# Order of TensorE's work in a 16-head cross-attention: scores and weighted sums in pairs of steps

## The edit

After the slots of an even step TensorE goes straight on to the slots of the next step; after those of an odd step it issues the weighted sums of the steps three and two before. Every matmul, buffer and wait stays; only TensorE's order changes. The other engines' programs are the same.

```diff
             slots(n, step)
-            if step >= 2:
-                weighted(n, step - 2)
-            elif n:
-                weighted(n - 1, XN_STEPS + step - 2)
+            if step % 2 == 0:
+                continue
+            for there in (step - 3, step - 2):
+                if there >= 0:
+                    weighted(n, there)
+                elif n:
+                    weighted(n - 1, XN_STEPS + there)
     for step in (XN_STEPS - 2, XN_STEPS - 1):
         weighted(XN_N - 1, step)
```

## The computation

```python
def _L1_xattn_ref(query, key, value, Wq, bq, Wk, bk, Wv, bv, Wo, bo):
    NUM_HEADS, HEAD_DIM = 16, 16
    ...
    q = split_heads(query @ Wq.T + bq)      # 4 x 16 x 256 x 16
    k = split_heads(key @ Wk.T + bk)        # 4 x 16 x 4096 x 16
    v = split_heads(value @ Wv.T + bv)
    scores = jnp.einsum('bhqd,bhkd->bhqk', q, k) / np.sqrt(HEAD_DIM)
    weights = jax.nn.softmax(scores, axis=-1)
    out = jnp.einsum('bhqk,bhkd->bhqd', weights, v)
    out = out.transpose(0, 2, 1, 3).reshape(b, -1, D_MODEL)
    return out @ Wo.T + bo
...
x = x + _L1_xattn_ref(_layernorm(x, axis=-1), ctx_1024, ctx_1024, ...)
```

## The kernel as it stood

| quantity | before |
|---|---|
| median of 3 runs | 2045.66 us (2039.83 to 2051.41) |
| the profiled execution: its time, its span | 2051.41 us, 2051.5 us |
| busy: PE, DVE, ACT | 1795.8 us (88%), 1518.3 us (74%), 1205.8 us (59%) |
| `maxima` reductions (DVE, 512) | 621.4 us busy, 42.7 us idle before them |
| exponentials (ACT, 1024) | 552.8 us busy, 71.9 us idle before them |
| matmuls of `exponentials`, `maxima`, `weighted` (PE) | 377.2, 371.8, 328.8 us busy |

### Profiler output for the unedited kernel

The page is one execution under the profiler, slowest core; times in us unless marked ns, Lnnn a source line. Parts: engine busy times, 40 slices in busy tenths (PEclk is TensorE's granted clock), DMA queues, the critical chain, the costliest instruction groups (busy, mean ns, idle before and its releaser), DMA issues. The chain is left out here.

```text
span 2051.5 us, 32916 instructions
## 1 busy us (share of the span) xinstructions
PE 1795.8 (88%) x12549; PEld 1222.8 (60%) x12549; DVE 1518.3 (74%) x1768; ACT 1205.8 (59%) x2132; POOL 234.1 (11%) x243
## 2 busy tenths in 40 slices
PE   7989998878888885799998799999999999996754
PEld 5877785456655663678787455555555555554523
DVE  6546553469988995565655689999998999983565
ACT  1333332587667762443534188888887888892463
POOL 4223301000000000222322000010010000000000
PEclk8999998999999997899999899999999999998977
DMA  9798842147755662121213956557566646510000
GB/s 360 265 326 317 316 160 88 65 163 255 249 203 206 227 242 81 62 68 65 67 44 65 147 129 128 100 112 126 114 106 109 128 98 120 95 26 12 1 0 21
DMA packets 172012, 280.32 MB, mean 137 GB/s; under 512 B 21568, under 2 KB 100672, under 8 KB 164688
## 3 DMA queue, kind: packets, MB, share of 16 engines
q1 hardware_dynamic: 170128, 277.72, 48.2%
q10 hardware_dynamic: 1728, 0.49, 0.2%
HBM read 187.50 MB, written 88.15 MB: 134 GB/s over the span
## 5 line engine op out<-in xcount | busy, mean ns | idle before, releaser
L2193 DVE TENSOR_REDUCE xn_peaks<-psum 128x2 f32<-128x1024 f32 x512 | 621.4, 1224 | 42.7 <-PE psum L2019 34.9
L2148 ACT ACTIVATE moe_mix_transposed<-psum 128x512 f32<-128x512 f32 x1024 | 552.8, 597 | 71.9 <-PE psum L2024 20.7
L2024 PE MATMUL psum<-xn_q_stack,xn_k_words 50*128 50x256 f32 x2048 | 377.2, 307 | 12.8 <-DVE xn_peaks L2193 6.3
L2024 PEld LDWEIGHTS psum<-xn_q_stack,xn_k_words 50*128 50x128 f32 x2048 | 249.8, 186 | 214.5 <-ACT moe_mix_transposed L2148 185.9
L2019 PE MATMUL psum<-xn_k_words,xn_q_stack 50*128 50x512 f32 x1024 | 371.8, 450 | 5.9 <-DMA xn_q_stack<-q_rows 3.8
L2056 PE MATMUL psum<-moe_mix_transposed,xn_v 128*32 128x256 f32 x4096 | 328.8, 393 | 2.0 <-issue 0.3
L2019 PEld LDWEIGHTS psum<-xn_k_words,xn_q_stack 50*128 50x128 f32 x1024 | 185.4, 185 | 14.2 <-DVE xn_peaks L2193 7.4
L1133 DVE TENSOR_TENSOR_SCAN mx_state<-mx_decay,mx_state 128x1024 f32<-128x1024 f32 x64 | 151.5, 2367 | 4.2 <-POOL mx_decay L858 4.2
L321 PE MATMUL psum<-xw_ctx_natural,xw_weights_transposed 128*128 128x256 f32 x512 | 124.8, 389 | 13.3 <-DVE xw_weights_transposed L473 13.1
L2056 PEld LDWEIGHTS psum<-moe_mix_transposed,xn_v 128*32 128x32 f32 x4096 | 81.8, 108 | 73.7 <-issue 8.3
L723 ACT ACTIVATE ctx_k_words<-psum,ctx_bk 128x512 fp32r<-128x512 f32 x128 | 86.6, 684 | 57.0 <-PE psum L153 35.2
(11 more groups left out here) (318 smaller groups left out, 2576.2 us busy)
## 6 DMA issues: line engine op xcount, KB each, us to landing
xn_k_words<-k_words SPq DMA_DIRECT2D x384, 128.0 KB, 6.7
ctx_words<-xw_ctx_transposed_words SPq DMA_DIRECT2D x64, 512.0 KB, 7.1
ctx_chunk_words<-ctx_words SPq DMA_DIRECT2D x64, 512.0 KB, 5.4
k_words<-ctx_k_words SPq DMA_DIRECT2D x128, 256.0 KB, 2.4
v_all<-ctx_v SPq DMA_DIRECT2D x32, 544.0 KB, 3.1
xn_v<-v_all SPq DMA_DIRECT2D x32, 544.0 KB, 4.9
xw_mask<-in_mask_BxSxS_ik SPq DMA_DIRECT2D x8, 2048.0 KB, 7.7
xw_ctx_natural<-in_ctx SPq DMA_DIRECT2D x32, 512.0 KB, 6.4
```

Source lines behind the costliest of these rows:

```text
L2024: return pe.matmul(PS[:, narrow_bank("exp", n, step, a), half * S:(half + 1) * S], K[n % XN_KSLOTS][narrow_rows(a), kt * P:(kt + 1) * P], ...
L2148: act.activation(t["weights"][:, step % 4, a, :, :], bank.rearrange("p (t s) -> p t s", t=2), ACT.Exp, scale=XN_SCALE).then_inc(s.taken, 1)
L2193: dve.tensor_reduce(t["peaks"][:, m % 2, q, :, c], PS[:, 2 * (x % 2):2 * (x % 2) + 2, :], AX.X, ALU.max).then_inc(s.top_read, 1)
```

## On the chip

The kernel now needs 2.3% more time.

| quantity | before | after |
|---|---|---|
| median | 2048.3 us (4 runs) | 2096.57 us (4 runs, 2093.97 to 2100.05) |
| ratio to before | | 1.0227, 95% interval 1.0188 to 1.0266 |
| span of the profiled execution | 2051.5 us | 2093.1 us |

A forecast was written before the change was run, and what follows sets the result against it. VectorE was taken to cap any gain, while the ring through three banks of exponentials added 0.06 to 0.2 us in each of 256 pairs, 14 to 50 us; with 18 us likeliest, it predicted 2064 us, range 2040 to 2090 us.

The forecast's parts named there:

- TensorE gains 0.1 to 0.25 us in two steps from fewer turns: On TensorE, halving the turns between scores and sums was estimated to give back 0.1 to 0.25 us of 2.48 us.
- VectorE caps the gain: VectorE's work stays 621.4 us with 42.7 us idle, mostly at the start and batch changes, limiting any gain.
- The ring through three banks of exponentials: Scores, activation, last scores, two sums: 2.52 to 2.66 us per two steps against 2.465 us, losing 14 to 50 us.
- Overlap that I can't see in the rows may hide the lower part: Unseen overlap may hide the lower part of the exponentials' ring loss; likeliest loss put at 18 us.
- The way to the other side: Two sums under 1 us, ring within VectorE's 2.465 us, about 10 us idle absorbed: about 2035 us; faster by over 0.5%: 0.12.

## Review

### Why the prediction was right in direction and wrong in size

**The main cause.** The kernel became slower, from 2048.3 to 2096.57 us, because two steps of scores in a row use the three PSUM banks of the exponentials four times, and the sums no longer fill the time in which ScalarE empties the first. TensorE waits for that bank in the middle of every pair, and a pair takes 2.65 us in place of 2.465 us. Halving the activation in the changed kernel, with nothing else touched, took 2096.57 us back to 2051.79 us (1.0006 of the kernel before); halving VectorE's reduction left it at 2091.39 us.

**TensorE gains 0.1 to 0.25 us in two steps from fewer turns: right.** With the activations cut to an eighth and the reductions to a half, the new order ran at 2.28 us for two steps, a little waiting included, against 2.46 us for the old order with the reductions halved. The two sums back to back took 1.00 us in place of twice 0.57 us. The Trainium skill, TensorEngine Tiling (Array Packing), Key Properties, says that changing the tiling mode drains TensorE. The 0.18 us agrees with that, as the scores use two halves of the rows and the sums four groups of columns, and the new order has two turns fewer in two steps; no run separates the drain from other costs of a turn.

**VectorE caps the gain: no gain came, but not for the reason given.** The forecast read VectorE's back-to-back reductions, 1.23 us each, as its limit. With the reductions halved the old order kept its 1.23 us a step, so VectorE didn't set it. And two reductions that are both ready take 2.36 us, not 2.46 us: VectorE starts one every 1.14 us, about 2.28 us for two steps by that estimate. What kept the gain from coming once activations were short is a second ring, through the two pairs of banks of the maxima. With the activations cut to an eighth the changed kernel took 2043.44 us, 0.9996 of before, at 2.47 us a pair; TensorE waited there for reductions and VectorE for maxima, and halving the reductions too brought 2012.95 us in the one run made. That this ring's 2.47 us lies so close to the old order's 2.465 us looks like chance; no run shows another reason.

**The ring through three banks of exponentials, added up part by part: right in mechanism, and in its sum with some luck.** The parts were forecast as 0.40 us to the first scores, 0.597 us of activation, 0.12 us for signals, 0.40 us for the last scores and 1.0 to 1.14 us for two sums, 2.52 to 2.66 us in all. Measured are 0.57 us from the start of the pair to the start of the activation, 0.65 us from there to the waiting weight load, 0.43 us, and 1.00 us: 2.65 us. The way to the first activation was mis-sized most; the rows of before gave the start of the matmuls, and the forecast took 0.40 us and a short signal where 0.57 us passed. No row stood behind the 0.12 us for signals: 0.40 and 0.12 us were to cover what took 0.57 and 0.05 us, 0.10 us more. The sum reached 2.65 us only at its upper end, which came from sums of 1.14 us; they took 1.00 us. Errors in opposite directions nearly cancelled there.

**"Overlap that I can't see in the rows may hide the lower part": this step failed.** The sum said 14 to 50 us; the forecast then took 18 us as the likeliest, 2064 us, and closed its range at 2090 us, inside its own sum, whose upper end was about 2096 us. Nothing was hidden: the parts measured in one pair, 0.57, 0.65, 0.43 and 1.00 us, stand end to end and make its 2.65 us. In such a ring each part waits for the one before it, so the parts add up, and 0.185 us in 256 pairs is 47 us of the 48 us measured.

**The way to the other side, a ring that fits inside 2.465 us: it didn't.** The sums took 1.00 us, near what it asked for, but the ring took 2.65 us.

**Where the gain went.** In a pair TensorE saves 0.18 us by the order, and its scores last 1.65 us in the changed kernel against 1.28 us where activations and reductions were cut: 0.37 us more of waiting. The difference, 0.19 us, is the loss.

### What to carry to other kernels

Before work on one engine is bunched, count the turns of each ring of buffers within a bunch: when a bunch of four uses three buffers, one full round trip (write, signal, read, signal) lies within the bunch, whatever the mean load of the reader is; here ScalarE was busy only 80 us of 100, and TensorE waited all the same. Add up such a ring part by part from the timeline and believe the sum, using the start of the reader and not the length of the writer's rows. And look for the next ring behind the one you found: the 0.18 us saved on TensorE were worth nothing even with the exponentials cut to an eighth, as the banks of the maxima then held the pair at 2.47 us.

### What the runs showed of the hardware

- Rows that stand back to back don't prove that an engine sets the pace. Before the change VectorE was busy 96.67 us of 100 and yet its work could be halved without the step getting shorter (1.23 us both times). A reduction lasts 1.22 us, but two that were both ready took 2.36 us, so the second started after 1.14 us; in the four that took 4.93 us before the change one started every 1.24 us. The rows look closed while each leaves about 0.1 us unused. TensorE's busy share says as little: 95.00 us of 100 in the changed kernel, with a wait in every pair. The Trainium skill, Perfetto Trace Analysis, Identifying the Most-Contended Engine, calls matmul busy time a poor measure of how close a kernel is to its limit, since matmuls are pipelined. The 95.00 us agree.
- An activation frees its bank only after its own full length, though several in a row overlap: four took 2.06 us, 0.52 us each, where one takes 0.60 us. In the ring the 0.60 us counts: the weight load that waited came 0.65 us after the activation's start, and 0.43 us after it where the activation took 0.38 us.
- From the first matmul of a pair to the start of the activation that reads its bank 0.57 us passed, in the old order and the new, although the two matmuls into that bank and the one between them start within 0.22 us. From the activation's end to the weight load that waited for it were about 0.05 us (1403.53 and 0.60 us, to 1404.18).
